# Layer two's adjacency strips as sixteen row-block transfers on all 128 partitions, in a two-layer graph kernel

## The chip, the cores and the metric

The kernel runs on one core of one Trainium2 chip. The metric is the device time of one execution in microseconds (us); lower is better. All times before are of the kernel without the change.

## The reference

x is 5120 x 64 and adj is a dense 5120 x 5120 matrix, both float32 (adj is mostly zeros, but nothing makes use of that). Two layers are computed, each on relu(layernorm(x)) and each added to x:

```python
h = jnp.maximum(_layernorm(x, axis=-1), 0.0)
# layer one
e = concatenate([par_u[0]*par_u[1]*(diag_u[:,None]*h[:2048] @ W_u) + h[:2048], ...same for items])
g = adj @ (adj.T @ e)
x = x + layernorm(g) * ln_gamma + ln_beta + h
# layer two
h = jnp.maximum(_layernorm(x, axis=-1), 0.0)
neigh = jnp.matmul(adj, h) / (jnp.sum(adj, axis=1, keepdims=True) + 1.0)
x = x + jnp.matmul(jnp.concatenate([h, neigh], axis=-1), W.T)
```

adj has 104.86 MB. It is read from device memory twice: once in layer one (both products are taken from one reading of a column panel) and once in layer two.

## The kernel before, in words

Five engines run their own instruction lists and meet at semaphores. Transfers are issued from two of them, SyncE (SP) and ScalarE (ACT), each of which has its own transfer queue; both queues are served by the same 16 DMA engines. GpSimd (POOL) issues only the stores of the output.

**Layer one.** adj comes in 20 panels of 256 columns, each as 5 chunks of 1 MB on 128 partitions (L312 and L313 wait for the slot, then SP issues). TensorE multiplies a chunk (L392), VectorE turns it in blocks of 32 x 32 (L719), TensorE multiplies the turned panel (L415, L422).

**Between the layers.** When the last panel's products are there (446 us in the profile), the layer norm of layer one, the residual, and the layer norm of layer two are computed; the last step writes f_sb, the left operand of layer two (L840).

**Layer two.** The output rows are taken in 10 groups R of 512 rows. For each group the 5120 columns come in three strips v = 0, 1, 2 of 2048, 2048 and 1024 columns, so there are 30 strips n = 3R + v. Strips lie in three slots used in turn (`strip_in(n)`). A strip has 16 row blocks of 32 rows. Inside a slot, quadrant g of the partitions (32g to 32g + 31) holds the g-th quarter of the strip's columns, partition 32g + k holds row k of each row block, and the row blocks m = 0 to 15 lie side by side in the free dimension: 16 x 512 numbers a partition for v = 0 and 1, 16 x 256 for v = 2. A strip is 4.19 MB, or 2.10 MB for v = 2.

Before the change one transfer fills one quadrant: 32 partitions, 16 runs of 2 KB (1 KB for v = 2) on each, from `strips(g, n)`. For R = 8 and 9 it is two transfers of half the row blocks each. SP issues quadrants 0 and 1 (L324), ACT quadrants 2 and 3 (L619 for strips 0 to 2, L636 from strip 3 on). In both, the outermost dimension of source and of destination is the 32 rows.

Strips 0 to 2 are issued by SP as soon as the last layer-one chunks have left their slots, and by ACT ahead of the five Square activations (L625) that the layer norm of layer two needs. Strip n from 3 on is issued when VectorE has turned strip n - 3 (`turned_by`). On ACT these issues stand in one list with the copies of fT (L641) and of the neighbour sums nT (L647, L652).

VectorE turns a strip in pieces of 1024 columns (L792, two pieces for v = 0 and 1 and one for v = 2, so five a group), TensorE multiplies each piece by f_sb into one PSUM bank (L543), and a group ends with a small product by W (L528, L530), three VectorE operations and the store. VectorE waits for the whole strip: `loaded(n)` counts 16 for each transfer.

Of the kernel before, what the change touches and what calls it, by code (L numbers as in the profile page):

```python
# [10 lines left out]
P = 128  # L11
HALF = 64
BLK = 32
# [3 lines left out]
def gnn_kernel(nc, x, adj, w_u, diag_u, par_u, w_i, diag_i, par_i, gamma, beta, w_l1, out):  # L17
    N, E = x.shape
# [8 lines left out]
    G = P // BLK  # L27
# [13 lines left out]
    GW = 512  # L41
    SW = 512
    GROUPS = N // GW
    SPLITS = 3
# [9 lines left out]
    with ExitStack() as ctx:  # L54
# [6 lines left out]
        def sem(name):  # L61
            return ctx.enter_context(nc.semaphore(name))
# [35 lines left out]
        def natural(s):  # L98
            n = s % RING
            return big[:, n * CHUNK:(n + 1) * CHUNK].rearrange("p (q c) -> p q c", q=CT)  # L100
# [11 lines left out]
        def strip_in(n):  # L112
            w = SW if n % SPLITS < 2 else SW // 2
            at = n % 3 * SLOT
            return big[:, at:at + w * GW // BLK].rearrange("p (b c) -> p b c", c=w)
# [52 lines left out]
        unit_full = [sem(f"unit_full{s}") for s in range(3)]  # L168
# [62 lines left out]
        SPLIT = MAIN * P  # L231
# [10 lines left out]
        def tiles(k):  # L242
            return slice(CT * k, CT * k + CT)
# [8 lines left out]
            s, r = divmod(part * HC + c, G)  # L252
            return 8 * r + 4 * v + s if v < 2 else MAIN + 2 * r + s

        def strips(g, n):

            R, v = n // SPLITS, n % SPLITS
            c, w = (v * SPLIT // 2 + g * SW, SW) if v < 2 else (SPLIT + g * SW // 2, SW // 2)
            place = strip_in(n)[BLK * g:BLK * g + BLK, :, :]
            if R < 8:  # L260
                rows_of = adj[0:SPLIT].rearrange("(a m r k) c -> a r k m c", a=2, m=16, r=G)
                return [(place, rows_of[R // 4, R % 4][:, :, c:c + w])]
            rows_of = adj[SPLIT:N].rearrange("(m r k) c -> r k m c", m=8, r=G)
            return [(place[:, 8 * r:8 * r + 8, :], rows_of[2 * (R - 8) + r][:, :, c:c + w]) for r in range(2)]

        def loaded(n):

            return sum(4 * 16 * (1 if m < 8 * SPLITS else 2) for m in range(n % 3, n + 1, 3))

        def turned_by(n):  # L270

            return n // SPLITS * HALVES + (2, 4, 5)[n % SPLITS]
# [31 lines left out]
        @block.sync  # L304
        def _(sp):
            for k in range(CHUNKS):
                sp.dma_start(xs[:, tiles(k), :], x_v[:, tiles(k), :]).then_inc(x_full[k], 16)
            for s in range(ALL):
                i, R = s // CHUNKS, s % CHUNKS
                if s >= RING:  # L310
                    sp.wait_ge(shared, s - RING + 1)
                    sp.wait_ge(flipped, s - RING + 1)  # L312
                sp.dma_start(natural(s), a_chunk[R][:, :, i * CW:(i + 1) * CW]).then_inc(full[s % RING], 16)  # L313
            for n in range(UNITS):
                if n < 3:
                    sp.wait_ge(shared, STRIP_AFTER[n][0])
                    sp.wait_ge(flipped, STRIP_AFTER[n][0])
                    sp.wait_ge(panel_used, 4 * STRIP_AFTER[n][1])
                    sp.wait_ge(rest_odd, 2 * CB * STRIP_AFTER[n][1])
                else:  # L320
                    sp.wait_ge(unit_t_full, turned_by(n - 3))
                for g in range(2):
                    for dst, src in strips(g, n):
                        sp.dma_start(dst, src).then_inc(unit_full[n % 3], 16)  # L324
            for u in range(2):
                sp.wait_ge(stored[u], 64 * 4 + 128)

# [226 lines left out]
        def _(act):  # L554
# [27 lines left out]
            for j in range(4):  # L582
                for r in range(G):
                    src = res_n[BLK * r:BLK * r + BLK, 0:MAIN, :].rearrange("p (a j s) e -> p j a s e", a=2, j=4)
                    dst = res[BLK * j:BLK * j + BLK, 0:MAIN, :].rearrange("p (r a s) e -> p r a s e", r=G, a=2)
                    act.dma_start(dst[:, r], src[:, j]).then_inc(res_full, 16)
                    src = res_n[BLK * r:BLK * r + BLK, MAIN:TILES, :].rearrange("p (j s) e -> p j s e", j=4)
                    dst = res[BLK * j:BLK * j + BLK, MAIN:TILES, :].rearrange("p (r s) e -> p r s e", r=G)
# [25 lines left out]
            for n in range(3):  # L614
                act.wait_ge(shared, STRIP_AFTER[n][0])
                act.wait_ge(flipped, STRIP_AFTER[n][0])
                for g in range(2, 4):
                    for dst, src in strips(g, n):
                        act.dma_start(dst, src).then_inc(unit_full[n], 16)  # L619
            for b in C1_ORDER:  # L620
                if b in POOL_CHUNKS:
                    act.wait_ge(c1_pool, POOL_CHUNKS.index(b) + 1)
# [6 lines left out]
            for R in range(GROUPS):  # L629
                for v in range(SPLITS):  # L630
                    n = R * SPLITS + v + 3
                    if n < UNITS:
                        act.wait_ge(unit_t_full, turned_by(n - 3))
                        for g in range(2, 4):
                            for dst, src in strips(g, n):
                                act.dma_start(dst, src).then_inc(unit_full[n % 3], 16)  # L636
                    if v == 0:
                        act.wait_ge(fT_psum, R + 1)
                        if R >= 2:
                            act.wait_ge(out_psum, R - 1)  # L640
                        act.copy(fT[:, R % 2, :, :], TT[:, 0:2 * P].rearrange("p (j r) -> p j r", j=2))\  # L641
                            .then_inc(fT_ready, 1)
                act.wait_ge(unit_used, (R + 1) * HALVES)
                if R >= 2:
                    act.wait_ge(out_psum, R - 1)
                if R < 8:
                    act.copy(nT[:, R % 2, :].rearrange("p (s j k) -> p s j k", j=4, s=4),  # L647
                             H[R % 2][:, :].rearrange("p (j s k) -> p s j k", j=4, s=4)).then_inc(nT_ready, 1)
                else:
                    by_half = nT[:, R % 2, :].rearrange("p (r s j k) -> p r s j k", r=2, j=4, s=2)  # L650
                    for r in range(2):
                        cp = act.copy(by_half[:, r], H[R % 2][:, :].rearrange("p (r j s k) -> p r s j k", r=2, j=4, s=2)[:, r])  # L652
                    cp.then_inc(nT_ready, 1)

        @block.vector
        def _(dve):
# [129 lines left out]
            def turn_half(h):  # L786
                n, part = h // HALVES * SPLITS + h % HALVES // 2, h % HALVES % 2
                if part == 0:
                    dve.wait_ge(unit_full[n % 3], loaded(n))
                if h >= PLACES:  # L790
                    dve.wait_ge(unit_used, h - PLACES + 1)
                dve.transpose(unit_t(h).rearrange("p c (b k) -> p b c k", k=BLK),  # L792
                              strip_in(n)[:, :, part * HC * BLK:(part + 1) * HC * BLK]
                              .rearrange("p b (c k) -> p b c k", k=BLK)).then_inc(unit_t_full, 1)
# [97 lines left out]
```

## Time and profile before

| what | value |
|---|---|
| three runs | 783.95, 784.62, 780.26 us (median 783.95) |
| the profiled execution | 781.76 us, its span 780.0 us |
| layer one up to its last product | 0 to 446 us |
| between the layers | 446 to 478 us |
| layer two | 478 to 780 us |
| TensorE / VectorE busy over the span | 84% / 68% |

The profile is of one execution. The span is the part of it between the first and the last instruction; 1.76 us lie around it. Windows of the profile give busy time by engine, the clock granted to TensorE as a share of full speed, the mean busy share of the 16 DMA engines (which can exceed 1, as packets overlap on an engine) and the rate moved. "DMA to landing" is the time from the issue of a transfer to its last byte.

### The profile page before, as it was taken

To read this page: it belongs to the slowest core of one execution; us is meant where nothing else is said; L and a number is where in the kernel's file an instruction comes from. 1 tells how busy PE (TensorE), PEld (TensorE's weight loads), DVE (VectorE), ACT (ScalarE), POOL (GpSimd) and SP (SyncE) were. 2 spreads that over 40 slices of the span, in tenths; PEclk is the share of its full clock that TensorE was granted. 3 is DMA by queue.
4 is the path that set the end of the run, shared out by engine and by line. 5 is a ranking of instruction groups with operands and counts; after the bars stand their busy time and mean duration, and the time that the engine had idled before them with its cause. 6 is when DMAs were issued, how large, how long until landed. Compare 5 with 4: busy or idle time off the path is not lost. (4 is left out here: it accounts for less than half of the span.)

```text
span 780.0 us, 14945 instructions
## 1 busy us (share of the span) xinstructions
PE 651.6 (84%) x6910; PEld 365.9 (47%) x6910; DVE 532.6 (68%) x325; ACT 37.8 (5%) x71; POOL 50.6 (6%) x73
## 2 busy tenths in 40 slices
PE   0919999999999999999999892887786786786883
PEld 0716666666666666666666591222222232222321
DVE  5895696666666666666666059968887877868872
ACT  3100000000000000000000111000000000000000
POOL 0510000000000000000000022001110100101104
PEclk9958999999999999999999975979999999989898
DMA  9999888888888888888810898999999999999950
GB/s 260 344 262 314 281 270 271 269 273 271 265 270 267 271 269 270 272 259 273 271 57 3 168 206 167 348 360 366 372 362 368 374 361 362 372 355 360 365 177 14
DMA packets 177890, 214.81 MB, mean 275 GB/s; under 512 B 11644, under 2 KB 136356, under 8 KB 177828
## 3 DMA queue, kind: packets, MB, share of 16 engines
q1 hardware_dynamic: 141072, 158.61, 64.2%
q10 hardware_dynamic: 35220, 53.93, 21.9%
q0 software_dynamic: 1536, 1.31, 0.5%
q8 instruction: 54, 0.88, 0.5%
q14 instruction: 8, 0.07, 0.0%
HBM read 211.21 MB, written 1.31 MB: 272 GB/s over the span
## 5 line engine op out<-in xcount | busy, mean ns | idle before, releaser
L719 DVE STREAM_TRANSPOSE big<-big 128x2048 f32<-128x2048 f32 x100 | 221.8, 2278 | 127.0 <-PE H L422 127.0
L543 PE MATMUL H<-big,e_sb 128*64 128x512 f32 x800 | 205.9, 664 | 76.9 <-DVE big L792 76.1
L792 DVE STREAM_TRANSPOSE big<-big 128x4096 f32<-128x4096 f32 x50 | 219.3, 4423 | 34.1 <-DMA big<-in_adj_dram 34.1
L392 PE MATMUL TT<-big,e_sb 128*64 128x256 f32 x1600 | 178.6, 382 | 0.0
L415 PE MATMUL H<-big,t_sb 32*64 32x512 f32 x2560 | 177.6, 590 | 0.7 <-ACT t_sb L596 0.7
L543 PEld LDWEIGHTS H<-big,e_sb 128*64 128x64 f32 x800 | 61.1, 150 | 206.7 <-issue 128.3
L392 PEld LDWEIGHTS TT<-big,e_sb 128*64 128x64 f32 x1600 | 113.6, 138 | 57.3 <-issue 1.3
L422 PE MATMUL H<-big,t_sb 32*64 32x256 f32 x1280 | 102.5, 375 | 2.4 <-issue 2.4
L415 PEld LDWEIGHTS H<-big,t_sb 32*64 32x64 f32 x2560 | 91.5, 132 | 19.6 <-issue 8.2
L422 PEld LDWEIGHTS H<-big,t_sb 32*64 32x64 f32 x1280 | 49.4, 131 | 55.7 <-PE H L422 27.8
L403 PEld LDWEIGHTS TR<-fold,tT 128*128 128x128 f32 x320 | 38.9, 198 | 9.6 <-issue 7.7
L403 PE MATMUL TR<-fold,tT 128*128 128x64 f32 x320 | 41.6, 285 | 1.6 <-DVE turn_rest L771 1.6
L359 POOL DMA_DIRECT2D out_dram<-obuf x32 | 17.5, 554 | 231.6 <-DVE obuf L857 231.6
L346 POOL TENSOR_TENSOR cen<-cen,res 128x512 f32<-128x512 f32 x3 | 4.2, 1427 | 417.9 <-DVE cen L816 417.9
L596 ACT COPY t_sb<-TR 128x504 f32<-128x504 f32 x20 | 11.6, 579 | 396.4 <-PE TR L403 358.4
L755 DVE COPY tT<-TT 128x1024 f32<-128x1024 f32 x20 | 23.8, 1188 | 2.9 <-PE TT L392 2.9
L850 DVE TENSOR_TENSOR o<-TR,rdeg 128x256 f32<-128x256 f32 x10 | 4.2, 425 | 27.8 <-PE TR L530 27.8
L800 DVE COPY big<-H 128x512 f32<-128x512 f32 x2 | 1.3, 685 | 21.8 <-PE H L422 21.8
L376 PE MATMUL H<-ident,big 128*128 128x128 f32 x20 | 4.5, 424 | 11.2 <-DVE big L695 11.2
L465 PE MATMUL H<-big 128*128 128x130 f32 x2 | 0.8, 505 | 14.8 <-DVE big L763 14.8
L647 ACT COPY big<-H 128x512 f32<-128x512 f32 x8 | 4.7, 586 | 144.7 <-PE H L543 123.3
L363 POOL DMA_DIRECT2D out_dram<-obuf x16 | 8.4, 536 | 34.9 <-DVE obuf L857 34.7
(122 smaller groups left out, 208.7 us busy)
## 6 DMA issues: line engine op xcount, KB each, us to landing
big<-in_adj_dram SPq DMA_DIRECT2D x132, 1024.0 KB, 9.9
big<-in_adj_dram ACTq DMA_DIRECT2D x32, 1024.0 KB, 15.4
big<-in_adj_dram SPq DMA_DIRECT2D x32, 512.0 KB, 15.1
big<-in_adj_dram ACTq DMA_DIRECT2D x32, 512.0 KB, 16.6
big<-in_adj_dram SPq DMA_DIRECT2D x8, 256.0 KB, 13.6
big<-in_adj_dram ACTq DMA_DIRECT2D x8, 256.0 KB, 14.4
big<-in_x_dram SPq DMA_DIRECT2D x5, 256.0 KB, 5.7
res<-cen ACTq DMA_DIRECT2D x16, 64.0 KB, 6.0
```

What stands on the lines that cost most here:

```text
L359: pool.dma_start(out_main[R // 4, R % 4, j], obuf[BLK * j:BLK * j + BLK, R % 2, :, :])\
L363: pool.dma_start(out_rest[2 * (R - 8) + r, j], obuf[BLK * j:BLK * j + BLK, R % 2, 2 * r:2 * r + 2, :])\
L392: mm = pe.matmul(TT[a:a + HALF, 0:CW], e_sb[:, CT * R + q, :], natural(s)[:, q, :], start=(R == 0 and q < 2), stop=(R == CHUNKS - 1 and q ...
L403: mm = pe.matmul(TR[:, b * E:(b + 1) * E], tT[:, b, :, :].rearrange("p r k -> p (r k)"), fold[:, :], start=True, stop=True)
L415: return pe.matmul(H[r][HALF * a:HALF * a + HALF, :], t_sb[p, i % 2, b, :], main[p, b, a, :, :], start=(i == 0 and b == 0), stop=(i == PAN ...
L422: return pe.matmul(H[4 + r // 2][HALF * a:HALF * a + HALF, n:n + 256], t_sb[p, i % 2, b, :], rest[p, b, :, :], start=(i == 0 and b < 2 and ...
L543: mm = pe.matmul(H[R % 2][a:a + HALF, :], f_sb[:, column_tile(v, part, c), :], unit_t(R * HALVES + h)[:, c, :], start=(h == 0 and c < 2), ...
L596: act.copy(t_sb[:, i % 2, :, 0:E - 1], TR[:, :].rearrange("p (b e) -> p b e", b=CB)[:, :, 0:E - 1])\
L647: act.copy(nT[:, R % 2, :].rearrange("p (s j k) -> p s j k", j=4, s=4), H[R % 2][:, :].rearrange("p (j s k) -> p s j k", j=4, s=4)).then_i ...
L719: dve.transpose(dst.rearrange("p b q k -> p q b k"), natural(s).rearrange("p q (b c) -> p q b c", c=BLK)).then_inc(flipped, 1)
L755: dve.tensor_copy(tT[:, :, :, :], TT[:, 0:CW].rearrange("p (b k) -> p b k", k=BLK).unsqueeze(2) .to_broadcast([P, CB, G, BLK])).then_inc(t ...
L792: dve.transpose(unit_t(h).rearrange("p c (b k) -> p b c k", k=BLK), strip_in(n)[:, :, part * HC * BLK:(part + 1) * HC * BLK] .rearrange("p ...
```

## The change

A strip now comes as 16 transfers, one for each row block m. Each covers all 128 partitions with one run of 2 KB (1 KB for v = 2) on each. Its source is 32 rows of adj, each cut in four pieces that go to the four quadrants; in the source's access pattern the four pieces are the outermost dimension (g, k, c: 4 x 32 x w), while the destination is 128 partitions x w. SP issues the even row blocks, ACT the odd ones, eight each; `loaded` counts 16 x 16 for each strip. The slots, their layout and every instruction that reads them stay as they are.

```diff
-        def strips(g, n):
+        def row_block(n, m):
 
             R, v = n // SPLITS, n % SPLITS
-            c, w = (v * SPLIT // 2 + g * SW, SW) if v < 2 else (SPLIT + g * SW // 2, SW // 2)
-            place = strip_in(n)[BLK * g:BLK * g + BLK, :, :]
-            if R < 8:
-                rows_of = adj[0:SPLIT].rearrange("(a m r k) c -> a r k m c", a=2, m=16, r=G)
-                return [(place, rows_of[R // 4, R % 4][:, :, c:c + w])]
-            rows_of = adj[SPLIT:N].rearrange("(m r k) c -> r k m c", m=8, r=G)
-            return [(place[:, 8 * r:8 * r + 8, :], rows_of[2 * (R - 8) + r][:, :, c:c + w]) for r in range(2)]
+            c, w = (v * SPLIT // 2, SW) if v < 2 else (SPLIT, SW // 2)
+            row = SPLIT // 2 * (R // 4) + P * m + BLK * (R % 4) if R < 8 else \
+                SPLIT + P * (m % 8) + BLK * (2 * (R - 8) + m // 8)
+            return strip_in(n)[:, m, :], adj[row:row + BLK, c:c + G * w].rearrange("k (g c) -> g k c", g=G)
+
+        ROW_BLOCKS = GW // BLK
 
         def loaded(n):
 
-            return sum(4 * 16 * (1 if m < 8 * SPLITS else 2) for m in range(n % 3, n + 1, 3))
+            return 16 * ROW_BLOCKS * (n // 3 + 1)
@@ SP
-                for g in range(2):
-                    for dst, src in strips(g, n):
-                        sp.dma_start(dst, src).then_inc(unit_full[n % 3], 16)
+                for m in range(0, ROW_BLOCKS, 2):
+                    dst, src = row_block(n, m)
+                    sp.dma_start(dst, src).then_inc(unit_full[n % 3], 16)
@@ ACT, strips 0 to 2 (and the same in the loop from strip 3 on)
-                for g in range(2, 4):
-                    for dst, src in strips(g, n):
-                        act.dma_start(dst, src).then_inc(unit_full[n], 16)
+                for m in range(1, ROW_BLOCKS, 2):
+                    dst, src = row_block(n, m)
+                    act.dma_start(dst, src).then_inc(unit_full[n], 16)
```

## Rows read from the trace of the kernel before

**Rows 1.** Page, part 2: the span in 40 slices of 19.5 us.
```profile
PE   0919999999999999999999892887786786786883
DVE  5895696666666666666666059968887877868872
DMA  9999888888888888888810898999999999999950
GB/s 260 344 262 314 281 270 271 269 273 271 265 270 267 271 269 270 272 259 273 271 57 3 168 206 167 348 360 366 372 362 368 374 361 362 372 355 360 365 177 14
```

**Rows 2.** Windows of layer two: us, engines busy, TensorE clock, DMA share, GB/s.
```profile
490.00:745.00 255.00, 197.62 (x830) 67.34 (x828) 202.92 (x69) 8.69 (x19) 17.51 (x32) 0.91 1.06 365
745.00:750.00 5.00, 3.19 (x16) 0.92 (x12) 3.10 (x1) 0.37 (x1) 0.00 (x0) 1.00 1.09 339
750.00:755.00 5.00, 3.60 (x12) 1.22 (x14) 5.00 (x2) 0.00 (x0) 0.00 (x0) 0.76 0.20 67
```

**Rows 3.** Waits between 490 and 765 us: in total, times, longest, in us.
```profile
DVE big L792 <- DMA big<-in_adj_dram: 34.1, 16, 3.9
```

**Rows 4.** Page, part 5: the turns and the products of layer two.
```profile
L543 PE MATMUL H<-big,e_sb 128*64 128x512 f32 x800 | 205.9, 664 | 76.9 <-DVE big L792 76.1
L792 DVE STREAM_TRANSPOSE big<-big 128x4096 f32<-128x4096 f32 x50 | 219.3, 4423 | 34.1 <-DMA big<-in_adj_dram 34.1
```

**Rows 5.** Transfer queues: packets, MB, share of 16 engines.
```profile
q1 hardware_dynamic: 141072, 158.61, 64.2%
q10 hardware_dynamic: 35220, 53.93, 21.9%
```

**Rows 6.** Transfer issues by line: count, KB each, median us to landing.
```profile
big<-in_adj_dram SPq DMA_DIRECT2D x132, 1024.0 KB, 9.9
big<-in_adj_dram ACTq DMA_DIRECT2D x32, 1024.0 KB, 15.4
big<-in_adj_dram SPq DMA_DIRECT2D x32, 512.0 KB, 15.1
big<-in_adj_dram ACTq DMA_DIRECT2D x32, 512.0 KB, 16.6
...
big<-in_adj_dram ACTq DMA_DIRECT2D x8, 256.0 KB, 14.4
...
res<-cen ACTq DMA_DIRECT2D x16, 64.0 KB, 6.0
...
big<-in_L_gnn_diag_i_dram ACTq DMA_DIRECT2D x1, 12.0 KB
```

**Rows 7.** Windows: layer one's start, SP's quadrants alone, ACT's quadrants alone.
```profile
10.00:20.00 10.00, 0.00 (x0) 0.00 (x0) 8.57 (x18) 4.60 (x7) 0.00 (x0) 1.00 1.08 348
...
443.00:456.00 13.00, 10.04 (x63) 9.29 (x64) 5.01 (x9) 4.61 (x9) 0.00 (x0) 0.74 1.07 204
457.00:482.00 25.00, 11.47 (x79) 11.38 (x77) 18.44 (x33) 2.94 (x6) 7.99 (x7) 0.61 1.08 206
```

**Rows 8.** Timeline, SP's queue: the issues of strips 0 to 2.
```profile
431.73 11.43 SPq L324 DMA_DIRECT2D big<-in_adj_dram  x6
```

**Rows 9.** Timeline of ScalarE and its queue, start us, us.
```profile
456.68 12.61 ACTq L619 DMA_DIRECT2D big<-in_adj_dram  x6
469.34 2.71 ACT L625 ACTIVATE e_sb<-cen 128x512 f32<-128x512 f32 x5 [12.48 <-issue]
```

**Rows 10.** Timeline: the first turns, strip 3's issue, the last turn.
```profile
478.02 13.09 DVE L792 STREAM_TRANSPOSE big<-big 128x4096 f32<-128x4096 f32 x3
...
486.81 0.85 SPq L324 DMA_DIRECT2D big<-in_adj_dram  x2
...
759.46 4.44 DVE L792 STREAM_TRANSPOSE big<-big 128x4096 f32<-128x4096 f32 x1
```

**Rows 11.** L324: ns min/median/max, first and last start us; below it us from issue to landing.
```profile
L324 SPq DMA_DIRECT2D big<-in_adj_dram x72: 311/452/4839, 431.7 to 736.0; - x72
...
DMA to landing us min/median/max: 7.2/14.9/23.6
```

More of the change, by code:

```diff
@@ L633, in _ @@
                         act.wait_ge(unit_t_full, turned_by(n - 3))
-                        for g in range(2, 4):
-                            for dst, src in strips(g, n):
-                                act.dma_start(dst, src).then_inc(unit_full[n % 3], 16)
+                        for m in range(1, ROW_BLOCKS, 2):
+                            dst, src = row_block(n, m)
+                            act.dma_start(dst, src).then_inc(unit_full[n % 3], 16)
                     if v == 0:
```

## The prediction

> **What bounds the kernel now.** I read the 40 slices first. Up to slice 21 TensorE is at 9 and the transfers run at some 270 GB/s: layer one is TensorE's, and the change does not touch it. From slice 25 on it is the DMA line that stands at 9, and the rate at 350 to 374 GB/s [rows 1]. The windows say so more sharply: between 490 and 745 us the 16 engines have a busy share of 1.06 at 365 GB/s, while TensorE works 198 of the 255 us and VectorE 203 [rows 2]. Next, who waits for whom: VectorE waits for transfers 16 times, 34.1 us in all, and what TensorE lacks it lacks because of VectorE's turns [rows 3, 4]. So layer two is bound by its transfers: strips 3 to 29 are 104.86 - 10.49 = 94.37 MB, and at 365 GB/s that is 259 of the 264 us between the issue of strip 3 at 487 and the last landing at about 751 [rows 2, 10]. A change of the transfers' rate passes into the time almost one for one, in one direction without limit, in the other until VectorE's 80% is full.
>
> **What rate the quadrants cost.** The next view is of the time before strip 3, where one queue at a time has work. From 443 to 456 us only SP's quadrants 0 and 1 are being filled, at 204 GB/s; from 457 to 482 only ACT's quadrants 2 and 3, at 206 GB/s; and in both the busy share is 1.07 to 1.08, as full as at 365 [rows 7]. So half of the partitions take only about 205 GB/s however many engines push, and this is what a transfer on all 128 partitions would cure: two halves could take up to 410. For one queue with all partitions the trace has layer one's first chunks, 1 KB runs at 348 GB/s [rows 7]. If all 16 engines work on every new transfer, the change is a gain. That has to be looked at first.
>
> **How many engines a transfer gets.** The packet counts of the queues tell it. For SP's queue: 100 chunks of 1024 runs, 5 transfers of x of 1024 runs, and 30 strips of 2 x 512 runs are 138,240 runs; 177 transfers were issued (the 132, the 32, 8 smaller and 5 of x; the last two not among the rows); 138,240 + 177 x 16 = 141,072, exactly the row [rows 5, 6]. So each transfer adds one closing packet per engine, and there all had 16 engines. All of them have an outermost dimension of 32 or 128. ACT's queue has 119 transfers: 72 of strips and 47 small ones, from the code. Their runs are 30,720 of strips, 1536 of the 32 res transfers (64 and 32 each), and 1064 of the fifteen loads of constants (16 and 24 of the two diag, 2 x 128 of par, 4 x 64 of the layer-one weights, 128 of beta, 2 x 64 of gamma, 4 x 64 of W): 33,320. With 16 closings each it would be 35,224; the row has 35,220 [rows 5, 6]. Four closings are missing, and one transfer of the list has an outermost dimension that 16 does not divide: diag_i with 24 rows. 12 engines with two rows each account for it exactly. So a transfer is dealt out to the engines in equal shares of its outermost dimension, and not all transfers get 16.
>
> The new transfers have 128 partitions as the destination's outermost dimension, but 4 column pieces as the source's (the diff: "g k c"). If the source is dealt out by that dimension, there are four shares, one for each quadrant, and only four engines can work on a transfer. The row does not show which side decides, as the two sides of diag_i are the same 24. An engine must read and write the same bytes, and 4 shares fit both sides, 16 only one. I take four engines as the likeliest.
>
> The Trainium skill states this rule (DMA: Bandwidth & Descriptors, section "Why a DMA increments its semaphore by 16 and not by 1"): the number of engines is the largest up to 16 that divides the slowest dimension of both sides, and from SP or ACT it is always the lowest-numbered ones. By that rule diag_i gets 12, as the count shows, and each new transfer gets the same four. The page's per-engine figure of about 27 GiB/s would make an estimate of 116 GB/s for four; no row shows an engine at that. A second rule of the page (section "Rules for kernel authors") speaks for the change: two transfers to disjoint partition halves are not worth it, one of 128 partitions should be used. By it the time would fall as in the first rival; the 205 GB/s of the half-filled windows agree with its direction.
>
> **The rate of four engines.** With 16 engines at a full busy share each carries 365 / 16 = 22.8 GB/s [rows 2]. That is a mix: four fifths of the bytes in 2 KB runs, a fifth in 1 KB runs. Layer one's start gives 348 / 16 = 21.8 for 1 KB [rows 7]. All 1 KB would be 87 GB/s for four; the steady mix is 91; the upper bound is two halves at 205, 25.6 an engine, 102.5 for four. With 12 engines silent the four meet less company than in the steady window, so a little above 91: I take 94 and keep 87 and 102.5 as ends.
>
> **The parts, by the change's own times.**
> 1. Strips 0 to 2, 10.49 MB. SP starts at 431.7 as before [rows 8], ACT at 456.7, as nothing ahead of them moves. At 94 GB/s they take 111.6 us and are there at about 544; now it is 482 [rows 7].
> 2. ScalarE's issues block it. Now its six issues take 12.6 us and the Squares start only at 469.3, with 12.48 us put down to issue [rows 9]. In 12.6 us at 206 GB/s 2.6 MB landed, 79 runs of 2 KB on each engine, of 6 x 32 = 192: some 113 can be outstanding. SP's row gives the same: 192 in 11.4 us [rows 8], about 2.2 MB or 67 landed, 125 outstanding. So a queue takes about 120 runs an engine, then the issuer waits. A new transfer gives each of four engines 128 / 4 = 32 runs, as an old one gave each of 16. Thus about four transfers can be outstanding, where 24 are to be issued ahead of L625. ACT is let go when four transfers of strip 2 (0.52 MB, 5.6 us) are left: 539. The Squares start at about 539 in place of 469.3. Behind them stands the whole layer norm: from the first Square to the first turn 8.7 us [rows 9, 10], so the first turn is at 548. Now this wait lies mostly beside TensorE's work up to 468; here that cover is gone.
> 3. Two turns later (8.8 us, as 478.0 to 486.8 [rows 10]) strip 3 is issued, at 557. The engines stand idle from 544 to 557.
> 4. Strips 3 to 29: 94.37 MB / 94 GB/s = 1004 us, up to 1561. TensorE and VectorE need 9 us a strip of 45, so two slots are always in the queue. Both issuers are blocked nearly all the time, as four transfers are 11 us of data. Behind ACT's issues stand the copies of fT and nT; the last copy of group R waits for the issues of strip 3R + 5, which end about 11 us before that strip has landed, so TensorE and VectorE have the small product done when the strip comes. Cost: nothing. The cover is those 11 us against about 5 us of copy, product and output; without it a group would lose those 5 us, 50 in all.
> 5. The end: from the start of the last turn to the end of the span 20.5 us [rows 10]: 1582. VectorE is not late now, so it starts at once upon landing, about a us after.
> 6. The issues themselves: 240 on each queue at a median of 0.45 us [rows 11] are 108 us, in place of 72; they lie beside 1130 us of transfers. The 240 x 2 closings of four packets are fewer than now. Nothing.
>
> Sum: span 1583, and 1.8 around it 1585. The three runs lie from 1.5 below to 2.9 above the profiled execution, which is nothing here. **I forecast 1585 us.** At 102.5 GB/s: strips 0 to 2 at 535, first turn 539, 921 us from 548, 21 more: 1492. At 87: 553, 557, 1085 us from 566: 1674. If the queue is deeper and ACT is not blocked, 13 us less.
>
> **Rivals.**
> - *Sixteen engines, full width, faster.* The destination's 128 decides. The place is the steady window: the rate goes from 365 towards 410, two halves at 205 [rows 7]. 94.37 MB then take 230 to 245 us in place of 259, VectorE's 203 of 255 us becoming 90%, still not the bound. The gain is 14 to 29 us: 753 to 768. It decides if the closings are 16 a transfer. For it: the rows of the half-filled windows. Against it: the missing four closings.
> - *Sixteen engines, the same rate.* In the steady window both halves are fed already, and 365 is close to 1.06 of busy share. The prefetch is quicker, but the first turn waits for f_sb, not for data. ACT must issue 24 transfers ahead of the Squares; 24 x 0.45 = 11 us, within the 12.6 of now. 778 to 790.
> - *Four engines for each transfer, but others for the next.* If the fours rotate, or each queue has its own, eight or more work at once. With eight, 188 GB/s: first turn about 517, 502 us from 526, 21 more: 1050. Against it: nothing in the rows shows it, as all other transfers but one have all 16.
>
> **How the numbers follow.** Four engines 0.87; rotating or separate fours 0.03; sixteen and faster 0.07; sixteen and the same 0.03. Within the first, the ends 1492 and 1674 hold the rate with some 0.94. The range is 1485 to 1680, which leaves out under 2 in 10, so it need not reach to the other cases. What a measurement can tell from no change is about 0.5%, 4 us. Faster 0.08, same 0.03, slower 0.89.
>
> **What would show it.** Packets of SP's queue: 107,520 + 105 x 16 + 30,720 + 240 x 4 = 140,880 with four engines, 143,760 with sixteen; ACT's 35,028 or 37,908. The window of layer two: DMA share near 0.27 at 92 to 96 GB/s. L625's idle time for issue some 82 us in place of 12.5, first turn near 548. VectorE waiting for transfers some 800 us in all. TensorE idle four fifths of layer two, its granted clock lower there, which costs nothing but a few us at the end. Wrong would be a share near 1 (a rival holds), or a share of 0.27 with a rate out of 87 to 102 (the per-engine rate was mis-sized).

## The result and the profile after

The changed kernel takes 1516.17 us (median of 4 runs, 1514.68 to 1517.58); the kernel before, on the same chip, 783.25 us. The ratio is 1.937, 95% interval 1.931 to 1.943. The prediction was 1585 us with a range of 1485 to 1680. The profiled execution has a span of 1512.9 us. Ratios here and below leave out executions that took over 1.5% longer than the fastest of the same kernel, which matters for the kernel with runs of 4 KB in quadrants.

The page of the changed kernel, its 40 slices (37.8 us each) and its queues; they answer to [rows 1] and [rows 5]:

```profile
PE   4599999999991051232212212411422122124014
DVE  7777666656640072212212302321122123023212
DMA  9988888888312212222222222222222222222221
GB/s 305 298 269 268 269 267 267 267 263 268 124 60 102 100 62 103 101 103 102 102 102 102 101 102 102 101 102 101 103 102 101 103 102 101 102 103 101 102 101 43
...
q1 hardware_dynamic: 140880, 158.61, 31.2%
q10 hardware_dynamic: 35028, 53.93, 9.5%
```

Layer one, which ends in slice 12, is as it was. From slice 13 on the rate is 100 to 103 GB/s and the DMA share 2 tenths, with TensorE and VectorE mostly idle; only slice 15, in which the gap before strip 3 lies, and the last one have less. The packet counts are those that the prediction worked out for four closings a transfer.

Windows of the changed kernel (columns as in [rows 2]): SP's first transfers alone; strips 0 to 2 from both queues; the gap before strip 3; strip 3 to the last landing.

```profile
432.00:444.00 12.00, 10.71 (x208) 7.14 (x209) 1.99 (x5) 2.48 (x6) 0.00 (x0) 1.00 0.27 103
457.00:500.00 43.00, 2.29 (x13) 2.20 (x12) 0.91 (x4) 0.00 (x0) 0.18 (x1) 0.50 0.26 102
...
540.00:545.00 5.00, 0.93 (x4) 0.37 (x6) 5.00 (x2) 0.00 (x0) 4.75 (x5) 0.50 0.00 0
...
550.00:1491.00 941.00, 244.47 (x898) 81.55 (x894) 215.37 (x75) 8.96 (x20) 21.80 (x40) 0.63 0.27 102
```

A share of 0.27 is a quarter of the 1.06 of [rows 2]: four engines of 16, each as full as before. One queue alone has 103 GB/s, both together 102 at the same share: they use the same four.

The timeline of the changed kernel around the Squares, its first turns and its last one, against [rows 9] and [rows 10]:

```profile
449.38 81.37 ACTq L618 DMA_DIRECT2D big<-in_adj_dram  x24
530.80 2.71 ACT L624 ACTIVATE e_sb<-cen 128x512 f32<-128x512 f32 x5 [81.24 <-issue]
...
539.49 21.74 DVE L791 STREAM_TRANSPOSE big<-big 128x4096 f32<-128x4096 f32 x5
...
548.28 27.24 ACTq L635 DMA_DIRECT2D big<-in_adj_dram  x8
...
1490.95 4.45 DVE L791 STREAM_TRANSPOSE big<-big 128x4096 f32<-128x4096 f32 x1 [7.22 <-DMA big<-in_adj_dram]
```

And who waits for the transfers now, in place of the 34.1 us of [rows 3]:

```profile
DVE big L791 <- DMA big<-in_adj_dram: 689.7, 27, 37.3
...
ACT t_sb L640 <- issue: 317.3, 9, 40.6
...
DVE s L830 <- ACT e_sb L624: 71.2, 1, 71.2
```

Where the 733 us went: the first turn is at 539.5 in place of 478.0, which is 61.5 us; from there to the last turn 951.5 us in place of 281.4, which is 670.1; and from the last turn to the end 22.0 in place of 20.5 us.

### The profile page after: what moved, and what is told of

Its sections match the earlier page's. It is cut to its first block and busy times, and to the rows that moved or that the text cites. A ratio compares the mean times of both kernels' runs of the same rounds, so it can differ in the third digit from the quotient of the medians.

```text
span 1512.9 us, 15281 instructions
## 1 busy us (share of the span) xinstructions
PE 678.2 (45%) x6910; PEld 369.8 (24%) x6910; DVE 533.9 (35%) x325; ACT 37.6 (2%) x71; POOL 50.3 (3%) x73
## 3 DMA queue, kind: packets, MB, share of 16 engines
q1 hardware_dynamic: 140880, 158.61, 31.2%
q10 hardware_dynamic: 35028, 53.93, 9.5%
## 5 line engine op out<-in xcount | busy, mean ns | idle before, releaser
L542 PE MATMUL H<-big,e_sb 128*64 128x512 f32 x800 | 238.8, 757 | 776.8 <-DVE big L791 776.7
L542 PEld LDWEIGHTS H<-big,e_sb 128*64 128x64 f32 x800 | 70.3, 175 | 930.6 <-issue 509.8
L830 DVE TENSOR_REDUCE s<-e_sb 128x8 f32<-128x512 f32 x5 | 3.1, 678 | 71.2 <-ACT e_sb L624 71.2
L595 ACT COPY t_sb<-TR 128x504 f32<-128x504 f32 x20 | 11.6, 580 | 395.8 <-PE TR L402 357.7
L640 ACT COPY t_sb<-TT 128x256 f32<-128x256 f32 x10 | 3.7, 374 | 317.3 <-issue 317.3
L527 PE MATMUL TR<-w1T,t_sb 128*128 128x128 f32 x40 | 6.8, 293 | 9.7 <-issue 8.1
```

The costliest lines, as they stand in the source:

```text
L527: pe.matmul(TR[:, j * P:(j + 1) * P], fT[:, R % 2, j, :], w1T[:, :], start=True, stop=True)
L542: mm = pe.matmul(H[R % 2][a:a + HALF, :], f_sb[:, column_tile(v, part, c), :], unit_t(R * HALVES + h)[:, c, :], start=(h == 0 and c < 2), ...
L595: act.copy(t_sb[:, i % 2, :, 0:E - 1], TR[:, :].rearrange("p (b e) -> p b e", b=CB)[:, :, 0:E - 1])\
```

## The experiments

The theory is "four engines": a transfer is dealt out to the engines by the outermost dimension of its source, four column pieces. The rival is "many small transfers": their number, their size or the walk over 128 partitions costs the time.

**Rows outermost.** The changed kernel with the source's first two dimensions swapped:

```diff
-            return strip_in(n)[:, m, :], adj[row:row + BLK, c:c + G * w].rearrange("k (g c) -> g k c", g=G)
+            return strip_in(n)[:, m, :], adj[row:row + BLK, c:c + G * w].rearrange("k (g c) -> k g c", g=G)
```

> The changed kernel with one letter pair swapped: the source pattern is k, g, c (32 rows outermost, then 4 pieces) in place of g, k, c. The same 16 transfers a strip, the same bytes, 128 runs of 2 KB (1 KB) on 128 partitions; only which partition gets which run differs, so layer two's numbers are not the reference's. Theory 'four engines' (a transfer is dealt out by the source's outermost dimension): 32 rows divide over 16 engines, the closings rise from 4 to 16 a transfer (143,760 packets on SP's queue), and the time falls from 1516 to 750-785 us. Rival 'many small transfers' (the number and size of the transfers or the walk over partitions cost the time): it stays near 1516. On the per-engine rate: if 365 GB/s of the kernel before was a common cap of 16 engines, the steady rate is again 360-370 and the time 775-785; if it came from quadrants colliding, the rate is 395-410 and the time about 755.

Measured 769.97 us, ratio to before 0.983 (0.977 to 0.989). Queues and the steady window:

```profile
q1 hardware_dynamic: 143760, 158.62, 62.6%
q10 hardware_dynamic: 37908, 53.94, 20.2%
```

```profile
490.00:740.00 250.00, 195.00 (x844) 66.32 (x842) 206.50 (x70) 9.07 (x20) 17.49 (x32) 0.94 1.06 378
```

Two letters turn 1516 us into 770 with the same number, size and run length of transfers, and the counts show 16 closings. The rival falls. The gain over the kernel before is 1.7%, 13 us. The steady rate of 378 GB/s is between the two values expected.

**Quadrants in four parts.** The kernel before, each transfer cut by row blocks:

```diff
+        def quarters(g, n):
+            for dst, src in strips(g, n):
+                for m in range(0, dst.shape[1], 4):
+                    yield dst[:, m:m + 4, :], src[:, m:m + 4, :]
...
-                    for dst, src in strips(g, n):
+                    for dst, src in quarters(g, n):
...
-            return sum(4 * 16 * (1 if m < 8 * SPLITS else 2) for m in range(n % 3, n + 1, 3))
+            return 16 * 16 * (n // 3 + 1)
```

> The kernel before with each quadrant transfer cut in four (four row blocks each): 16 transfers a strip, 8 on each queue, 256 KB (128 KB) each, as many and as large as in the changed kernel, but 32 rows outermost on both sides. Theory 'four engines': 16 engines, so within 1% of the kernel before, 780-790 us. Rival 'many small transfers': near 1516 us, or at least far above before.

Measured 795.3 us, ratio 1.016 (1.010 to 1.022), slightly above what was expected.

```profile
490.00:740.00 250.00, 191.01 (x784) 65.70 (x782) 193.94 (x64) 8.04 (x17) 15.32 (x28) 0.90 1.06 346
```

Sixteen transfers a strip cost 1.6% in quadrants: 346 GB/s in place of 365. Of the 94% of the change they are a small part.

**Eight pieces, two pieces.** The changed kernel, with as many rows and pieces that the transfer stays the same size (two pieces: `adj[row:row + 64, c:c + 2 * w]` with g = 2, the row kept within adj):

```diff
-            return strip_in(n)[:, m, :], adj[row:row + BLK, c:c + G * w].rearrange("k (g c) -> g k c", g=G)
+            return strip_in(n)[:, m, :], adj[row:row + 16, 0:8 * w].rearrange("k (g c) -> g k c", g=8)
```

> The changed kernel, but each transfer reads 16 rows in 8 column pieces (g, k, c with 8 outermost) from the first 4096 (2048) columns: the same bytes, run lengths and 128 partitions, other data of adj, so layer two's numbers are not the reference's. Theory 'four engines' (one engine for each piece): 8 engines at 25.5 GB/s, 204 GB/s, DMA share near 0.53, span 955-985 us. Rival 'many small transfers': near 1516.

> The changed kernel, but each transfer reads 64 rows in two column pieces (2 outermost): the same bytes, run lengths and 128 partitions, other data of adj. Theory 'one engine for each piece': two engines at 25.5 GB/s, 51 GB/s, DMA share near 0.13. Strips 0 to 2 then take 206 us, the first turn is near 640, strips 3 to 29 take 1850 us from 650: 2500-2540 us. Rival: four engines is a floor or the fall has another cause: near 1516.

Measured 1002.4 us with eight and 2550.9 us with two (one run each), a little above both ranges (the range for eight is of the span, which was 1000.5 us). Windows of the kernel with eight, then of the one with two:

```profile
560.00:900.00 340.00, 155.74 (x599) 52.74 (x597) 149.61 (x52) 6.12 (x13) 15.31 (x28) 0.74 0.54 203
```

```profile
700.00:2400.00 1700.00, 226.41 (x752) 81.24 (x752) 185.36 (x64) 8.04 (x17) 17.56 (x32) 0.57 0.14 51
```

51, 102 and 203 GB/s, at shares of 0.14, 0.27 and 0.54: the number of pieces is the number of engines, each at 25.4 to 25.5 GB/s. The closings say the same: SP's queue has 140,400 packets with two pieces and 141,840 with eight, which are two and eight closings a transfer. With eight, the span is 15.5 us above its range. ScalarE's issues held the Squares until 481.9 us, and the engines stood still for some 13 us, from 486 us until strip 3 was issued at 499.4; the expectation names no such gap.

**ScalarE's first issues moved.** The changed kernel, the 24 issues of strips 0 to 2 behind the second square root:

```diff
-            for n in range(3):
-                act.wait_ge(shared, STRIP_AFTER[n][0])
-                act.wait_ge(flipped, STRIP_AFTER[n][0])
-                for m in range(1, ROW_BLOCKS, 2):
-                    dst, src = row_block(n, m)
-                    act.dma_start(dst, src).then_inc(unit_full[n], 16)
             for b in C1_ORDER:
...
             act.activation(s2[:, :], s1[:, :], ACT.Sqrt).then_inc(c1std_ready, 1)
+            for n in range(3):
...
+                    act.dma_start(dst, src).then_inc(unit_full[n], 16)
```

> The changed kernel with ScalarE's 24 issues of strips 0 to 2 moved behind its second square root (L626), so that the Squares of layer two's norm are not held. Theory 'blocked issuer': the Squares start near 455 in place of 530.8, f_sb is there near 470, the first turn waits for data and not for f_sb, and the 14 us in which the engines moved nothing (536 to 550) go: 1498-1508 us. Rival: the gap is made elsewhere (slots, landing): 1514-1519 us, no change.

Measured 1504.6 us, 11.6 less than the changed kernel; the ratios to before are 1.921 (1.911 to 1.931) and 1.937 (1.931 to 1.943), measured at different times, so the intervals all but touch. The profile is clearer: the Squares no longer wait behind issues, the first turn is at 503.9 and waits for data, and the engines do not stop:

```profile
503.86 8.77 DVE L791 STREAM_TRANSPOSE big<-big 128x4096 f32<-128x4096 f32 x2 [34.37 <-DMA big<-in_adj_dram]
```

```profile
530.00:560.00 30.00, 9.22 (x32) 2.65 (x32) 8.77 (x2) 0.00 (x0) 0.00 (x0) 0.67 0.26 100
```

Of the 71 us that VectorE waited behind ScalarE's issues, only these 12 reach the end; the rest lies beside the loading.

**Both queues in one half.** The kernel before, quadrants 0 and 2 on SP (`for g in (0, 2)`), 1 and 3 on ACT (`for g in (1, 3)`).

> The kernel before with the quadrants dealt otherwise: SP issues quadrants 0 and 2, ACT 1 and 3, so that both queues work in the same half of the partitions at the same time. Engines a transfer: 16, as before. Theory 'half the partitions take 205 GB/s': the steady window falls from 365 towards 205 GB/s, time 880-970 us if both queues stay in step, less if they drift apart. Rival '205 is what one queue gives' (the windows before strip 3 had one queue at work): no change, 780-790 us.

Measured 945.5 us (one run), as the theory has it.

```profile
500.00:700.00 200.00, 101.03 (x382) 33.63 (x378) 95.20 (x33) 4.06 (x9) 8.86 (x16) 0.75 1.08 225
```

Sixteen engines, a full share, the same transfers as before, and 225 GB/s in place of 365. So a half of the partitions does limit the rate, with two queues at work as well, and the kernel before avoids it by giving each queue a half of its own.

**GpSimd issues the odd row blocks.** The changed kernel with ACT's transfers on GpSimd, their own semaphore, stores a group or two later:

```diff
+            def odd_blocks(n):
...
+                for m in range(1, ROW_BLOCKS, 2):
+                    dst, src = row_block(n, m)
+                    pool.dma_start(dst, src).then_inc(pool_full[n % 3], 16)
```

> The changed kernel with GpSimd issuing the odd row blocks in ScalarE's place, on a semaphore of its own; the stores of a group go one to two groups later. The transfers are the same, four column pieces outermost. Theory by this case's rows (a transfer gets four engines, and all from SP and ACT the same four): if a transfer from GpSimd also gets four, but others for each transfer, its half no longer queues behind SP's, SP's half alone then sets the time: 52.4 MB at 102 GB/s, about 515 us of layer two, 950-1010 us. If GpSimd's use the same four engines: 1500-1530 us. If GpSimd's own issuing is slow, somewhere between.

Measured 1264.8 us (one run): between the first two cases. Between 500 and 700 us:

```profile
500.00:700.00 200.00, 60.32 (x232) 19.82 (x234) 59.38 (x19) 1.92 (x4) 41.88 (x63) 0.65 0.55 131
```

A share of 0.55 is more than four engines, so GpSimd's transfers do go to others as well; but the strip comes at 131 GB/s and not at 200. GpSimd's own issuing, the third case, does not explain it: an issue takes 0.68 us, and GpSimd stood idle 536 us in all before its issues, waiting for VectorE's turns. GpSimd's queue counts 56,576 packets where the runs and closings would be 36,096. Why it is slow stays open.

**The first strips from GpSimd, and both halves together.** Two changes of the kernel before. In the first, GpSimd issues quadrants 2 and 3 of strips 0 to 2 when layer one's products are done; in the second SP waits for the same. ScalarE's issues of these strips go, and VectorE waits for GpSimd's transfers too (cut here):

```diff
+            pool.wait_ge(panel_used, 4 * PANELS)
+            pool.wait_ge(rest_odd, 2 * CB * PANELS)
+            for n in range(3):
+                for g in range(2, 4):
+                    for dst, src in strips(g, n):
+                        pool.dma_start(dst, src).then_inc(pool_full[n], 16)
@@ second kernel, SP
-                    sp.wait_ge(panel_used, 4 * STRIP_AFTER[n][1])
-                    sp.wait_ge(rest_odd, 2 * CB * STRIP_AFTER[n][1])
+                    sp.wait_ge(panel_used, 4 * PANELS)
+                    sp.wait_ge(rest_odd, 2 * CB * PANELS)
```

> The kernel before with GpSimd issuing quadrants 2 and 3 of strips 0 to 2 once layer one's products are done, in ScalarE's place. The Squares are no longer behind issues (12.48 us in the kernel before). Theory 'the issues are covered by TensorE's work up to 468 us': under 1 us from that alone; the prefetch's upper half starts some 12 us earlier. 778-783 us. Rival 'the blocked issues cost before, too': 771-776 us.

> As e8_pool_first_strips, and SP also waits for the end of layer one's products before strip 0. In the kernel before, TensorE lost 2.4 us to 'issue' in its last layer-one products and then ran at half clock, with the engines saturated at 205 GB/s beside it; in the changed kernel and in e1_rows_outermost it did not, and the norm was ready some 8 us earlier. Theory: with nothing in the queues until 442, TensorE runs on and both halves then load at 365 GB/s (29 us, to about 472); f_sb near 469, strip 3 issued at about 479 in place of 487: 772-776 us. Rival: the later start of the prefetch makes the first turn wait for data: 783 us or more.

Measured 782.1 us, ratio 1.000 (0.997 to 1.003), and 780.9 us, ratio 0.996 (0.992 to 0.9997). In the kernel before, ScalarE's blocked issues cost nothing that these runs can tell (0.3%). The first kernel's trace shows why: its Squares are done at 463.5 us in place of 472.1, but VectorE takes up their sums only at 468.2, when TensorE's products of the norm are there, and the first turn is at 476.3 in place of 478.0. In the second kernel the norm is ready early and strip 0 is turned from 469.3 on, but the three strips load at 244 to 305 GB/s in place of 365, and of the 9 us about 3 reach the end:

```profile
469.33 8.77 DVE L796 STREAM_TRANSPOSE big<-big 128x4096 f32<-128x4096 f32 x2
479.88 13.10 DVE L796 STREAM_TRANSPOSE big<-big 128x4096 f32<-128x4096 f32 x3 [1.78 <-DMA big<-in_adj_dram]
```

**Runs of 4 KB, full width.** As rows outermost, with 8 transfers a strip (the loops over m and `loaded`, cut here, follow):

```diff
-            return strip_in(n)[:, m, :], adj[row:row + BLK, c:c + G * w].rearrange("k (g c) -> k g c", g=G)
+            return strip_in(n)[:, m:m + 2, :].rearrange("p m c -> p (m c)"), \
+                adj[row:row + BLK, 0:2 * G * w].rearrange("k (g c) -> k g c", g=G)
```

> As e1_rows_outermost (32 rows outermost, sixteen engines, all 128 partitions), but 8 transfers a strip with runs of 4 KB (2 KB for v = 2) in place of 16 with 2 KB (1 KB); the pieces are read from columns 0 to 4095 (0 to 2047), so layer two's numbers are not the reference's. e1 moved 378-380 GB/s, 23.7 an engine, where four engines made 25.5 each. Theory 'a run has a fixed cost on its engine': 395-410 GB/s and 755-762 us. Rival 'sixteen engines share a cap': the rate stays at 375-385 and the time at 768-772.

Measured 748.18 us, ratio 0.954 (0.948 to 0.961), somewhat better than expected.

```profile
490.00:710.00 220.00, 177.70 (x786) 61.18 (x784) 193.34 (x68) 7.67 (x16) 17.56 (x32) 0.95 1.03 406
```

406 GB/s are 25.4 an engine, what two, four and eight engines make with the shorter runs. So the 378 of rows outermost was not a cap that sixteen engines share; it goes with shorter runs, or more transfers, on all sixteen.

**Runs of 4 KB in quadrants.** This was meant as the version that beats both: the reference's result, quadrant transfers, the main columns in 1024-column runs. Only the transfers are shown; layer one's chunks are also turned in two instructions each, and a group has 72 products in place of 40.

```diff
-            c, w = (v * SPLIT // 2 + g * SW, SW) if v < 2 else (SPLIT + g * SW // 2, SW // 2)
+            c, w = (g * 2 * SW, 2 * SW) if v < 2 else (SPLIT + g * SW // 2, SW // 2)
...
-                rows_of = adj[0:SPLIT].rearrange("(a m r k) c -> a r k m c", a=2, m=16, r=G)
-                return [(place, rows_of[R // 4, R % 4][:, :, c:c + w])]
+                rows_of = adj[0:SPLIT].rearrange("(m a r k) c -> a r k m c", a=2, m=16, r=G)[R // 4, R % 4]
+                return [(place, rows_of[:, 8 * v:8 * v + 8, c:c + w] if v < 2 else rows_of[:, :, c:c + w])]
```

> A kernel with the reference's result that takes the long runs of e10_rows_4kb to the quadrant transfers of the kernel before: the 4096 main columns come in runs of 4 KB (1024 columns a quadrant, 8 row blocks a strip, so a group's first two strips are its upper and lower 256 rows), the last 1024 columns as before in 1 KB runs. For that the row a partition holds is chosen otherwise throughout (tile 8j + 2s + a), layer one's chunks are turned in two instructions, and layer two has 72 products a group in place of 40. Sixteen engines, 32 rows outermost. Theory 'a run has a fixed cost on its engine': quadrants cost some 4% against full width, 375-385 GB/s in the steady window in place of 365, 765-776 us. Rival 'quadrants set the rate, not the runs': 360-368 GB/s, 780-788 us. Rival 'the extra products and turns become the bound': slower than before.

Six executions took 810.4 to 833.0 us, median 823.4. The ratio, 1.039 (1.033 to 1.045), is that of the two fastest, 810.4 and 816.7; the traced one took 829.4, so its rate is from the slow end. It is slower in all of them, and in the trace not for the reason of the third rival: neither engine is full, VectorE waits for data, and the rate is down. Windows, and VectorE's waits from 500 to 780 us:

```profile
560.00:700.00 140.00, 99.43 (x640) 57.63 (x642) 96.61 (x34) 3.83 (x8) 8.67 (x16) 0.85 1.05 314
...
DVE big L804 <- DMA big<-in_adj_dram: 65.5, 16, 5.2
```

314 GB/s with 4 KB runs where 2 KB runs made 365, on 32-partition transfers. The first turn is also later, at 484.8 us in place of 478.0, so some 7 us are lost before layer two. Long runs helped at full width and did not in this kernel with quadrants. The theory of a fixed cost for each run, which this kernel was built on, is not enough. The cause stays open: the kernel changes the layout of the rows and the number of products together with the runs, and no run takes that apart.

## Why the prediction was right, and what it mis-sized

**The mechanism** held. Four closings a transfer (140,880 and 35,028 packets, as forecast), a share of 0.27, the same four engines for both queues, and a gain once 32 rows stand outermost: 770 us, just short of the 753 to 768 of the first rival. So what the prediction set against its own forecast, that one transfer over all partitions beats two in halves, is true here only if all sixteen engines work on it. What let it be seen was the four packets missing from ACT's queue [rows 5, 6]; without them the view that half the partitions take only 205 GB/s [rows 7] would have led to a gain. That observation was right as well, as both queues in one half show; it was only not what the change did.

By the Trainium skill's rule (DMA: Bandwidth & Descriptors, section "Why a DMA increments its semaphore by 16 and not by 1") the two, four and eight pieces get two, four and eight engines, and 32 rows get sixteen; this case's traces agree, with SP's packets of 140,400, 140,880, 141,840 and 143,760 and shares of 0.14, 0.27, 0.54 and 1.06. Where the prediction left open which side decides, the runs show that a source of four pieces is enough to limit a destination of 128 partitions.

**The rate of four engines** is the term that was mis-sized, part 4 and part 1 of the sum: 94 GB/s taken, 102 measured in the windows, which is the upper bound given. (The stores of the output are in the 102; strips 3 to 29 alone, 94.37 MB in the 942.7 us below, make 100.1.) The lower values came from dividing the rate of sixteen engines by four. Among four, an engine carries 25.5 GB/s in 2 KB runs and, in the windows of the 1 KB strips, 24 (96 / 4); among sixteen, with both kinds of strips in the window, it carried 23.6 at full width (378 / 16) and 22.8 in quadrants. The estimate of 116 GB/s for four was reached in no window. "Silent engines are less company" was the right direction and too timid. At 102.5 the prediction's own sum was 1492 us; with 94 it said 1585. Strips 3 to 29 took 951.5 - 8.8 = 942.7 us from the first issue of strip 3 to the start of the last turn, forecast 1004. At 102.5 it would be 921; the 1 KB runs at 96 GB/s add 12 us, and the rest, some 10, was not taken apart (stores and the last landing lie in it).

**ScalarE blocked by its issues.** The depth of the queue was sized well: ScalarE was let go some 5.5 us before the loading ended at 536 us, forecast 5.6. The gap in which the engines stood still was 14 us, forecast 13, and moving the issues took 11.6 us away. That the wait before the Squares was 81.2 us, forecast 82, is in part luck, as two misses cancel. "Nothing ahead of them moves" was wrong: ScalarE began its issues at 449.4, 7.3 us before the 456.7 of the forecast, because layer one's last product was done at 441 and not at 446 (more on that at the end). And at the true rate the loading ended 8 us before the forecast's 544. The first turn came at 539.5, which is the forecast for 102.5 GB/s (539), not that for 94 (548).

**What was priced at nothing.** The issues and the copies behind them: ScalarE's fT copies waited 317 us for their turn, and the rate did not fall for it in any slice of layer two after the gap. VectorE's waits for transfers were 690 us, forecast some 800: about 60 of the difference is the rate, and 35 it stood waiting for a group's small product instead, which cost nothing as the transfers ran on. (Part 6 of the prediction sets 108 us of issues against 72; the 72 is the number of issues before, their time was 32 us.) The tail was 22.0 us in place of 20.5, as TensorE's last products took 5.06 us in place of 3.65: after an idle stretch its granted clock was at 0.50, the lower level, and rose during them (0.50 from 1495 to 1497 us, 0.78 from there to 1500).

## What to carry to other kernels

A transfer's width is not its number of partitions: look at which dimension stands outermost on each side, since four pieces there mean four engines, and a row block split by columns over the partitions puts the small number there. Swapping the source's dimensions is no repair by itself: it sends the runs to other partitions, and the kernel with rows outermost does not return the reference's result. The quadrant transfers of the kernel before have 32 rows outermost and the right places. Before widening a transfer, count the closing packets of a queue and compare the DMA share with 16 engines; the share, not the rate, tells whether engines are idle or full. And a bandwidth divided by a number of engines was, in these runs, a lower bound on what fewer engines do.

## What the runs showed of the hardware beyond that

- At a full share, sixteen engines moved 204 to 225 GB/s into one half of the partitions, 314 to 365 with a quadrant on each of two queues in opposite halves, and 378 (mostly 2 KB runs) to 406 GB/s (mostly 4 KB) across all 128. (The 314 is from the execution of 829.4 us.)
- In the kernel before, TensorE stopped for 2.4 us in its last layer-one products for nothing that the profile shows, and then ran the first products of the norm at the lower of its clock's two levels (0.50 of full speed); in the changed kernel it did neither. From the waits and the windows of the kernel before:

```profile
PE H L422 <- issue: 2.4, 1, 2.4
```

```profile
446.00:451.00 5.00, 4.24 (x21) 4.10 (x20) 2.63 (x5) 2.50 (x6) 0.00 (x0) 0.50 1.06 204
```

and the window of the same products in the changed kernel, where they start at 442.1 in place of 446.9:

```profile
441.00:446.00 5.00, 4.02 (x43) 3.86 (x35) 3.57 (x7) 3.42 (x7) 0.00 (x0) 1.00 0.27 103
```

  f_sb was ready at 478.0 there and at 469.5 in the changed kernel with its issues moved. The stop was there in the kernels that load one half of the partitions at full share just then (1.6 to 2.4 us in five of them). It was not there where the loading starts later, or goes over the full width from SP alone. But it is no matter of the half alone: with GpSimd issuing full-width transfers, at shares of 0.92 to 1.13 and 154 to 188 GB/s, it was the longest, 5.2 us. What TensorE waits for was not tried; the page also lists a queue that carries instructions (q8, 54 packets), and whether TensorE waited for these no run shows.
